# Splitting half of the second context product into high and low parts

## The edit

The first three chunks (CS = 3) of `down` become three fp32r products each, of high and low parts of both operands; the other three stay plain fp32 and now run first. For this, ScalarE writes `cn_hi`, an fp32r copy of three chunks of the context, in step i for sequence i, between the copy of `xnt` and the exponentials of the softmax of sequence i+2. GpSimd then writes `cn_lo`, the difference, between its addition to `xin` and its products for the softmax. ScalarE evicts the transposed gelu as `gt_hi` (three chunks) and `gt` (the fourth) instead of four at once, and VectorE writes `gt_lo`. `cn_hi` and `cn_lo` have two buffers each. The first GpSimd work of phase 4 waits for the last `down`.

```
--- before.py
+++ after.py
@@ -37,6 +37,7 @@
 CF, CR = C // P, C % P
 CC = CF + 1
 CHALF = 362
+CS = 3
 E, EF = 8, 256
 FC = E * EF // P
 MAX_REL = 512
@@ -970,6 +971,9 @@
         g = sb("g", [T, C])
         cn_raw = [sb(f"cn_raw{n}", [P, CC, D]) for n in range(2)]
         gt = sb("gt", [P, CC, T])
+        cn_hi, cn_lo = ([sb(f"cn_{m}{n}", [P, CS, D], F32R) for n in range(2)] for m in ("hi", "lo"))
+        gt_hi, gt_lo = sb("gt_hi", [P, CS, T], F32R), sb("gt_lo", [P, CS, T], F32R)
+        cnhi_ok, cnlo_ok, gtlo_ok = s3("cnhi_ok"), s3("cnlo_ok"), s3("gtlo_ok")
 
         p_pt = [ps("ppt0"), ps("ppt1")]
         p_att = ps("patt")
@@ -1028,6 +1032,9 @@
             for i in range(B - 2, B + 1):
                 step(i, i % 2)
 
+        def loaded_cn(eng, b, par):
+            eng.wait_ge(ld_cn[par], 3 * DMA * (b // 2 + 1) if isinstance(b, int) else 3 * DMA // 2 * (b - par + 2))
+
         def row(ap, b):
             return ap[b] if isinstance(b, int) else ap[bass.ds(b, 1)].rearrange("o p f -> (o p) f")
 
@@ -1119,6 +1126,13 @@
                 if there(b):
                     pool.wait_ge(ld_x, 2 * DMA * (b + 1))
                     nc.gpsimd.tensor_tensor(xin[:], xin[:], bo_row[:], ALU.add).then_inc(xb_ok, 1)
+                b = i
+                if there(b):
+                    pool.wait_ge(cnhi_ok, b + 1)
+                    if after(b, 2):
+                        pool.wait_ge(dn_ok, b - 1)
+                    nc.gpsimd.tensor_tensor(cn_lo[par][:], cn_raw[par][:, 0:CS, :], f32(cn_hi[par][:]),
+                                            ALU.subtract).then_inc(cnlo_ok, 1)
                 b = i + 2
                 if left(b):
                     pool.wait_ge(rsum_ok, b + 1)
@@ -1163,6 +1177,10 @@
                         act.wait_ge(up_ok, 2 * b)
                     nc.scalar.activation(xnt[:].rearrange("p c t -> p (c t)"), p_xt[:, 0:DC * T],
                                          ACT.Copy).then_inc(xtev_ok, 1)
+                    loaded_cn(act, b, par)
+                    if after(b, 2):
+                        act.wait_ge(dn_ok, b - 1)
+                    nc.scalar.activation(cn_hi[par][:], cn_raw[par][:, 0:CS, :], ACT.Copy).then_inc(cnhi_ok, 1)
                 b = i + 2
                 if left(b):
                     act.wait_ge(nmax_ok, b + 1)
@@ -1187,7 +1205,9 @@
                     act.wait_ge(gt_ok, 2 * b + 1)
                     if after(b, 1):
                         act.wait_ge(dn_ok, b)
-                    nc.scalar.activation(gt[:, 0:4, :].rearrange("p c t -> p (c t)"), p_xt[:, 0:4 * T],
+                    nc.scalar.activation(gt_hi[:].rearrange("p c t -> p (c t)"), p_xt[:, 0:CS * T],
+                                         ACT.Copy).then_inc(gtev_ok, 1)
+                    nc.scalar.activation(gt[:, CS:4, :].rearrange("p c t -> p (c t)"), p_xt[:, CS * T:4 * T],
                                          ACT.Copy).then_inc(gtev_ok, 1)
                     act.wait_ge(gt_ok, 2 * b + 2)
                     nc.scalar.activation(gt[:, 4, :], p_att[:, 0:T], ACT.Copy)
@@ -1264,6 +1284,13 @@
                     dve.wait_ge(stats_ok, b + 1)
                     hold(nc, spot[:])
                     nc.vector.bn_aggr(mv[:], stats[:]).then_inc(mv_ok, 1)
+                b = i
+                if there(b):
+                    dve.wait_ge(gtev_ok, 3 * b + 2)
+                    if after(b, 1):
+                        dve.wait_ge(dn_ok, b)
+                    nc.vector.tensor_tensor(gt_lo[:].rearrange("p c t -> p (c t)"), p_xt[:, 0:CS * T],
+                                            f32(gt_hi[:]).rearrange("p c t -> p (c t)"), ALU.subtract).then_inc(gtlo_ok, 1)
                 b = i + 1
                 if there(b):
                     dve.wait_ge(rstd_ok, b + 1)
@@ -1320,7 +1347,7 @@
             def attention(b):
                 pe.wait_ge(ld_v, 2 * DMA * (b + 1))
                 if after(b, 2):
-                    pe.wait_ge(gtev_ok, 2 * (b - 1))
+                    pe.wait_ge(gtev_ok, 3 * (b - 1))
                 pe.wait_ge(ptev_ok, HP * (b + 1))
                 for o in range(HG):
                     for j in range(HP):
@@ -1344,7 +1371,8 @@
             def x1_t(b):
                 pe.wait_ge(xn_ok, b + 1)
                 if after(b, 1):
-                    pe.wait_ge(gtev_ok, 2 * b - 1)
+                    pe.wait_ge(gtev_ok, 3 * b - 1)
+                    pe.wait_ge(gtlo_ok, b)
                 for c in range(DC):
                     last = nc.tensor.transpose(p_xt[:, c * T:(c + 1) * T], xn[:, c * P:(c + 1) * P], ident[0:T, 0:T])
                 last.then_inc(xt_ok, 1)
@@ -1376,19 +1404,21 @@
                 nc.tensor.transpose(p_att[0:CR, T:2 * T], g[:, CF * P:C], ident[0:T, 0:T]).then_inc(gt_ok, 1)
 
             def down(b, par):
-                if isinstance(b, int):
-                    pe.wait_ge(ld_cn[par], 3 * DMA * (b // 2 + 1))
-                else:
-                    pe.wait_ge(ld_cn[par], 3 * DMA // 2 * (b - par + 2))
+                loaded_cn(pe, b, par)
                 scores_out(b + 3, 0)
                 if after(b, 1):
                     pe.wait_ge(x2_ok, b)
-                for c in range(CC):
-                    if c in (0, 4):
-                        pe.wait_ge(gtev_ok, 2 * b + 1 + c // 4)
+                pe.wait_ge(gtev_ok, 3 * b + 2)
+                for c in range(CS, CC):
+                    if c == 4:
+                        pe.wait_ge(gtev_ok, 3 * b + 3)
                     r = P if c < CF else CR
-                    last = nc.tensor.matmul(p_x2[0:T, :], gt[0:r, c, :], cn_raw[par][0:r, c, :],
-                                            start=c == 0, stop=c == CC - 1)
+                    nc.tensor.matmul(p_x2[0:T, :], gt[0:r, c, :], cn_raw[par][0:r, c, :], start=c == CS, stop=False)
+                pe.wait_ge(gtlo_ok, b + 1)
+                pe.wait_ge(cnlo_ok, b + 1)
+                for c in range(CS):
+                    last = mm3(nc, p_x2[0:T, :], (gt_hi[:, c, :], gt_lo[:, c, :]),
+                               (cn_hi[par][:, c, :], cn_lo[par][:, c, :]), False, c == CS - 1)
                 last.then_inc(dn_ok, 1)
 
             def norm_t():
@@ -1567,6 +1597,7 @@
                     if more and f == NORM:
                         unit(g + 1)
 
+            pool.wait_ge(sem("p3_dn_ok"), B)
             nc.gpsimd.memset(b2_raw[:], 0.0).then_inc(zero, 1)
             nc.gpsimd.memset(sel_f[:], 0.0).then_inc(set_ok, 1)
             pool.wait_ge(set_ok, 1)
```

## What the kernel has to compute

```
def _L0_xattn_ref(x, w1, w2):
    h = jnp.einsum('eth,efh->etf', x, w1)
    g = jax.nn.gelu(h, approximate=True)
    out = jnp.einsum('etf,efh->eth', g, w2)
    return out
...
x = x + _L0_attn_ref(_layernorm(x), ...)
x = x + _L0_xattn_ref(_layernorm(x), ctx_1024, ctx_1024)
x = x + _L0_ffn_ref(_layernorm(x), ...)
```

## The kernel as it stood

| | before |
|---|---|
| median of 3 runs | 1628.73 us (1628.24 to 1629.84) |
| profiled execution | 1626.8 us, span 1625.0 us |
| PE busy | 1529.1 us (94%) |
| ACT busy | 786.5 us (48%) |
| DVE busy | 841.8 us (52%) |
| POOL busy | 226.9 us (14%) |
| chain that ended last | PE 84%, DVE 5%, ACT 4%, DMA 4% |

### One profiled run, no edit

The page is one execution under the profiler, slowest core; times in us unless marked ns, Lnnn a source line. Parts: engine busy times, 40 slices in busy tenths (PEclk is TensorE's granted clock), DMA queues, the critical chain, the costliest instruction groups (busy, mean ns, idle before and its releaser), DMA issues.

```text
span 1625.0 us, 29538 instructions
## 1 busy us (share of the span) xinstructions
PE 1529.1 (94%) x10132; PEld 1230.0 (76%) x10132; DVE 841.8 (52%) x1603; ACT 786.5 (48%) x2055; POOL 226.9 (14%) x296
## 2 busy tenths in 40 slices
PE   5999999976999999999999988999999999999997
PEld 4888888854555555555555548899999999999997
DVE  6666666654545555555555435554444443435332
ACT  4555555554777677767776624422222222222211
POOL 1000000012223222332232212200000000000000
PEclk9999999997999999999999999999999999999999
DMA  5777666679899999899989843411111111111011
GB/s 149 246 238 226 225 225 224 203 240 274 236 270 250 272 279 270 247 274 280 267 250 273 256 111 107 122 37 31 31 31 33 31 31 32 32 31 41 1 41 31
DMA packets 163308, 262.00 MB, mean 161 GB/s; under 512 B 61778, under 2 KB 90578, under 8 KB 160030
## 3 DMA queue, kind: packets, MB, share of 16 engines
q1 hardware_dynamic: 163230, 260.97, 55.0%
HBM read 180.86 MB, written 80.08 MB: 161 GB/s over the span
## 4 chain that ended last, share of the span: by engine, by line
PE 84%; DVE 5%; ACT 4%; DMA 4%; issue 2%; POOL 1%; SPq 0%; ACTq 0%; DVEq 0%; POOLq 0%
PE p_px L1390 10%; PE p_pup L1363 10%; PE p_pout L56 5%; PE p_ph L56 5%; PE p_ring L56 5%; PE p_ph L57 5%; PE p_ph L58 5%; PE p_pout L58 5%; PE p_pout L57 5%; PE p_ring L57 5%; PE p_ring L58 5%; PE p_ppt L1316 3%; PE p_pr L857 3%; DMA p_w_raw<-in_w 2%; PE p_po L58 2%
## 5 line engine op out<-in xcount | busy, mean ns | idle before, releaser
L1608 ACT ACTIVATE arena<-p_ph,p_b_col 128x400 f32<-128x400 f32 x128 | 76.0, 594 | 390.6 <-PE p_ph L58 390.5
L1707 DVE TENSOR_TENSOR arena<-arena,p_pg 128x400 f32<-128x400 f32 x128 | 72.9, 569 | 319.4 <-ACT arena L1608 317.3
L1170 ACT ACTIVATE p_k<-p_k,p_smax 100x100 f32<-100x100 f32 x496 | 179.7, 364 | 37.8 <-DVE p_smax L1219 37.8
L56 PE MATMUL p_pout<-p_hg_hi,p_w_lo 128*128 128x400 f32 x512 | 183.2, 358 | 2.0 <-DVE p_hg_lo L1713 1.9
L58 PE MATMUL p_pout<-p_hg_hi,p_w_hi 128*128 128x400 f32 x512 | 176.4, 344 | 0.0
L57 PE MATMUL p_pout<-p_hg_lo,p_w_hi 128*128 128x400 f32 x512 | 176.2, 344 | 0.0
L1390 PE MATMUL p_px<-p_cn_raw,p_gt 128*100 128x512 f32 (+1 forms) x384 | 172.9, 600 | 0.5 <-ACT p_gt L1190 0.5
L1363 PE MATMUL p_pup<-p_ct_raw,p_xnt 128*100 128x360 f32 (+1 forms) x512 | 163.0, 471 | 0.1
L1363 PEld LDWEIGHTS p_pup<-p_ct_raw,p_xnt 128*100 128x100 f32 x512 | 82.4, 166 | 67.0 <-issue 5.1
L1390 PEld LDWEIGHTS p_px<-p_cn_raw,p_gt 128*100 128x100 f32 (+1 forms) x384 | 62.0, 168 | 86.3 <-issue 85.9
L557 ACT ACTIVATE p_rs<-p_pr 100x1592 f32<-100x1592 f32 x64 | 96.4, 1506 | 45.3 <-PE p_pr L857 41.7
(11 more groups left out here) (253 smaller groups left out, 3373.7 us busy)
## 6 DMA issues: line engine op xcount, KB each, us to landing
p_ct_raw<-in_ctx_t SPq DMA_DIRECT2D x32, 1444.0 KB, 6.4
p_cn_raw<-in_ctx_n SPq DMA_DIRECT2D x32, 1280.0 KB
rel_scratch<-p_rs SPq DMA_DIRECT2D x32, 1194.0 KB
p_xt<-rel_scratch SPq DMA_DIRECT2D x32, 600.0 KB
p_w_raw<-in_w SPq DMA_DIRECT2D x32, 256.0 KB, 2.7
q_scratch<-p_q SPq DMA_DIRECT2D x8, 800.0 KB, 5.2
k_scratch<-p_k SPq DMA_DIRECT2D x8, 800.0 KB, 7.9
mem_scratch<-p_w_raw SPq DMA_DIRECT2D x8, 800.0 KB, 3.9
```

Source lines behind the costliest of these rows:

```text
L56: nc.tensor.matmul(out, w[1], x[0], start=first, stop=False)
L1170: last = nc.scalar.activation(sc[:, h, :], sc[:, h, :], ACT.Exp, bias=nmax[:, h:h + 1], scale=SCALE, accum_out=sums[:, h:h + 1])
L1608: nc.scalar.activation(h[:, f % 2, :], p_h[f % 2][:, 0:GT], ACT.Gelu, bias=b1_col[:, f:f + 1]).then_inc(gelu_ok, 1)
L1707: nc.vector.tensor_tensor(h[:, f % 2, :], h[:, f % 2, :], p_g[:, 0:GT], ALU.mult).then_inc(mul_ok, 1)
```

## Timing with the edit

Run time went up by 4.5%.

The changed kernel takes 1703.3 us (1700.2 to 1706.3) against 1628.5 us before: the ratio is 1.045, with a 95% interval of 1.0429 to 1.0472. It is slower by 75 us. The forecast was 1671 us with a range up to 1688, so the direction was right and the size was not.

The account below looks back on a forecast made before the run. TensorE bounds phase 3 but falls behind ScalarE's wait for the context: 38.9 us per two steps against 36.1, 1.4 us more a step, +40 us over some 30 steps and about 2 for phase 4, giving 1671 us, range 1648 to 1688.

Parts of the forecast that it names:

- TensorE's saving of 0.5 us a step, about 17 us: Phase 3, down on TensorE: three chunks go from 2.6 us to 2.1 a step, about 17 us over 32 sequences.
- 2 more: Phase 4: its later start adds about 2 us.
- The landing, placed by GpSimd's addition to `xin`: Phase 3, context load: lands at about 720.3, 12.8 us after the end of up, though ScalarE wants it at 715.07.
- the way from its start to the end of gelu: Phase 3, ScalarE: copy, table load, exponentials and gelu take 11.1 us from the landing, so gelu ends near 731.4.
- The cycle of two steps in 38.9 us: Phase 3: up's end to landing 12.8 us, to gelu's end 11.1, to the end of the up after next about 15; before, 36.1.
- about 15 us: Phase 3, TensorE: last part of the two-step cycle, from the end of gelu to the end of the up after next.
- Or somewhat less where idle time before the scores is absorbed.: Phase 3: a step grows by 1.4 us, or somewhat less if idle time before the scores absorbs some; no size given.
- The other side, 1614 us if the context lands by 717: Phase 3: ScalarE's copy hides in its 1.3 us wait and gelu's slack, 1628.7 - 17 + 2; chance of faster 0.09.

## Review

### Why the direction was right and the size was wrong

The change makes the kernel slower because ScalarE now reads each sequence's context a step and a half before its old reader did, and it has not landed then. This wait alone costs 89.7 us: with it and without GpSimd's long subtraction the kernel takes 1707.7 us, with neither it takes 1618.0. Some 37 us of the 89.7 (33 in the changed kernel) are TensorE running at half its clock after it has stood idle for gelu: that is what 14 (12) steps took more behind such a wait. With eight more matmuls a step in TensorE's idle time, whose results nothing reads, the kernels take 32 to 36 us less (28 to 31). The rest of the 89.7 us is the longer cycle itself.

- **TensorE's saving of 0.5 us a step, about 17 us.** Right within a few us. With the wait and the subtraction taken out the kernel takes 1618.0 us against 1629.6 (ratio 0.9921), 12 us less where 17 less and 2 more were forecast, and a step takes 17.57 us against 18.04. Behind the last `down` the changed kernel takes 1.6 us more than the one before, forecast at about 2.
- **The landing, placed by GpSimd's addition to `xin`, whose load follows the context's in the queue.** Right within 0.6 us: forecast 12.8 us behind the end of `up`, in the changed kernel's trace 12.4 to 13.4, median 13.0, in the 14 steps in which ScalarE stands over 4 us for it. The copy (1.48 us, forecast 1.45) and the way from its start to the end of gelu (11.36 us, forecast 11.1) fit too.
- **The cycle of two steps in 38.9 us, 19.45 a step.** This is the step that failed, and by one term. The cycle was right: two pairs of steps of the changed kernel that ran at a granted clock of 1.00 took 38.9 and 39.0 us. The term that was mis-sized is the last, "about 15 us" from gelu to the end of the `up` after next. It was taken from the steps of the kernel before, in which TensorE rested for some 0.5 us at a time. Now it stands up to 4.0 us for gelu in nearly every second step, and the granted clock goes from 1.00 to 0.50. From the gelu transposes to the start of the next `up` the 12 slow steps need 12.6 us instead of 9.85, and `up` itself 5.1 more, so that the term is 17.7 us and not 15. The 12 steps add up to 33 us, as much as the time lies above the forecast (1703.3 against 1671). The Trainium skill, "TensorE: Matmul & The Clock Gate", section "HAM oscillation — how this bites in real kernels", describes a loop in which every wait for data throws the array back to half clock, so that the wait is paid a second time in the work behind it. This case's trace agrees, with 0.50 behind 3.50 us of waiting.
- **What the useless products show.** With those eight matmuls in every step the granted clock stays at 1.00, and the changed kernel takes 1672.0 us, 28 to 31 less. That this is one microsecond from the forecast of 1671 is luck: with the products TensorE's own work takes 19.0 us a step, so that this kernel is held up by that and hardly by gelu.
- **"Or somewhat less where idle time before the scores is absorbed."** Not where it was needed: an allowance was made for less than the sum and none for more, and the upper bound of 1688 left no room for a second price of the same wait.
- **GpSimd's subtraction** was taken as free. It is not by itself: with the wait gone and the full subtraction there the kernel takes 1644.0 us, 26 more than without it, as VectorE's cast for the projection takes 2.9 us in the mean, where the kernel before had 0.70, and TensorE stands 26.3 us for VectorE. In the changed kernel it adds nothing (1703.3 us with it, 1707.7 without): TensorE would wait for gelu in that step anyway, 3.4 to 4.0 us without the subtraction, and with it for example 1.45 us for VectorE and then 1.5 for gelu. Leaving it out of the sum did no harm here, by luck and not by reasoning.
- **The other side, 1614 us if the context lands by 717.** The time was right for that case (1618.0 us measured without the wait and the subtraction), and its condition did not hold. By 717 meant 9.5 us behind the end of `up` in the trace before; in the changed kernel's stretch shown `up` ended at 709.7, the xnt copy was done at 718.0, and the load landed near 723, 13.4 us behind `up`.

What stays open: how much a better place for the copy would bring, behind the exponentials for instance, where the context has landed. It was not tried.

### What to carry to other kernels

Before giving a loaded tile a new reader, find when it lands, not when it is sent: the next transfer's first user in the same queue dates it, here within 0.6 us. If the sum then says that TensorE will stand still for some microseconds, price the wait twice, once as idle time and once as slow work behind it (2.7 us more, here, behind waits of up to 4.0 us). Rows before that show full clock prove nothing, as they had no such gap. And where two costs fall into the same step they don't add up: here 90 and 26 us alone made 85 together.

### What the runs showed of the hardware

- **Added work can speed TensorE up.** 1.84 us of useless products per step, 59 us in all, took the changed kernel from a ratio of 1.045 to 1.028, by keeping the granted clock at 1.00 instead of 0.93 over the middle of phase 3 (500 to 900 us).
- **Two short rests did not cost the clock where one long one did.** In the changed kernel a single wait of 3.65 us was followed by a granted clock of 0.50. Where TensorE waited 1.45 us and then 1.5 us, with the projection's matmuls between, the clock stayed at 1.00. That is seen in two steps; other steps with two waits (1.3 and 2.0 us, for one) did lose it.
- **A running GpSimd operation holds some of VectorE's until it ends, however small they are.** The scaling of 16 columns took 4.61 us instead of 0.17, the subtraction of 128x400 took 5.02 instead of 0.58, the cast 4.28 instead of 0.37; each began while GpSimd's addition of 1.3 us ran and ended 0.04 to 0.42 us after its subtraction of 3.4 us behind it, so that the hold lasted over both. In the record this is a long VectorE operation, not idle time, and only the line's minimum and median tell it from real work. Others are not held: while GpSimd's products for the softmax ran from 732.37 to 735.66 in the changed kernel, VectorE's addition from PSUM and its statistics over 512 columns took their usual 0.69 us each. The Trainium skill, "SBUF — State Buffer", section "🔬 SBUF: two separate sides", calls it an exclusive lock on a port pair that the two engines share, taken by VectorE's operations in a two-port mode or with two inputs in SBUF, where the loser waits out the whole instruction. The trace agrees in which operations are held: the subtraction has two inputs in SBUF, the addition from PSUM and the statistics have one at most. That the cast and the scaling ran in a two-port mode, no run here shows.
